# State-space blocks: order of the softplus chains, of the sums and of the copies, and one buffer moved from h to hc

## The diff under test

BEHIND becomes 2 (was 3), h has 3 buffers (was 4), hc has 3 and db 2 (2 each before). The softplus chain has ten stages in place of eight: GpSimd's difference stays stage 6, its delta x u becomes stage 7, and TensorE's transposes and ScalarE's copy into duT are stages 8 and 9 (both 7 before). The tables place the stages anew, and ScalarE copies Y after step n = 2 of the next group (was n = 3).

```diff
-X_SLOTS, O_SLOTS = 4, 2
+X_SLOTS, B_SLOTS, C_SLOTS = 3, 2, 3
-BEHIND = 3
+BEHIND = 2
-        db = sb("db", [128, O_SLOTS, L])
-        hc = sb("hc", [128, O_SLOTS, L])
+        db = sb("db", [128, B_SLOTS, L])
+        hc = sb("hc", [128, C_SLOTS, L])
-        def chain(b, turned):
-            return (b, 0), (b + 1, 1, 2, 3), (b + 2, 5, 6), (b + 3, 4), (turned, 7)
-        PLAN_3 = planned((("delta", 0), chain(8, 17)), (("delta", 1), chain(19, 28)), (("delta", 2), chain(30, 39)), *NEXT)
-        FIRST_3 = planned((("delta", 1), ((24, 0, 1, 2, 3, 5), (25, 4, 6), (31, 7))),
-                          (("delta", 2), chain(32, 40)), *NEXT)
-        TURN_3 = planned((("turn", 0), ((14, 0), (15, 1))), (("turn", 1), ((25, 0), (26, 1))),
+        PLAN_3 = planned((("delta", 0), ((7, 0), (8, 1, 2, 3), (9, 5, 6), (10, 4), (11, 7), (17, 8, 9))),
+                         (("delta", 1), ((18, 0), (20, 1, 2, 3), (21, 5), (22, 4, 6), (24, 7), (28, 8), (29, 9))),
+                         (("delta", 2), ((30, 0), (31, 1, 2, 3), (32, 5, 6), (33, 4), (34, 7), (39, 9), (40, 8))), *NEXT)
+        FIRST_3 = planned((("delta", 1), ((24, 0, 1, 2, 3, 5), (25, 4, 6), (26, 7), (31, 8, 9))),
+                          (("delta", 2), ((32, 0), (33, 1, 2, 3), (34, 5, 6), (35, 4, 7), (40, 8, 9))), *NEXT)
+        TURN_3 = planned((("turn", 0), ((13, 0), (14, 1))), (("turn", 1), ((25, 0), (26, 1))),
-                         (("delta", 0), ((8, 0, 1, 2, 3), (9, 4, 5, 6), (15, 7))),
-                         (("delta", 1), ((16, 0, 1, 2, 3), (17, 4, 5, 6), (23, 7))))
+                         (("delta", 0), ((8, 0, 1, 2, 3), (9, 4, 5, 6, 7), (15, 8, 9))),
+                         (("delta", 1), ((16, 0, 1, 2, 3), (17, 4, 5, 6, 7), (23, 8, 9))))
...
                         e.tensor_tensor(out=d, in0=d, in1=sp_e[0:P, :], op=ALU.subtract)\
                             .then_inc(delta_done.sem, 1)
+                    if stage == 7:
                         if i == 0:
...
-                    if i >= O_SLOTS:
-                        e.wait_ge(summed.sem, I.at(summed, earlier("O", s, O_SLOTS) + 1))
+                    if i >= C_SLOTS:
+                        e.wait_ge(summed.sem, I.at(summed, earlier("O", s, C_SLOTS) + 1))
...
-                    if n == 3 and g:
+                    if n == 2 and g:
                         evac(g - 1)
```

More of the change, by code:

```diff
@@ L278, in at_start @@
                 bt(0, stage)
-            for stage in range(8):
+            for stage in range(10):
                 delta_of(0, 0, stage)
@@ L313, in count_units @@
                          delta=lambda k, tile, stage: unit(("delta", k, tile), sum_done, k * T + tile + 1)
-                         if stage == 0 else unit(("duT", k, tile), duT_done, k * T + tile + 1) if stage == 7 else None,
+                         if stage == 0 else unit(("duT", k, tile), duT_done, k * T + tile + 1) if stage == 8 else None,
                          turn=lambda k, tile, stage: stage or unit(("turn", tile), turn_done, tile + 1))
@@ L495, in times_b @@
                         e.wait_ge(row_loaded[0][n].sem, row_at(I, k, nh, 0, n))
-                    if i >= O_SLOTS:
-                        e.wait_ge(scan_done.sem, I.at(scan_done, earlier("O", s, O_SLOTS) + 1))
-                    e.tensor_tensor(out=db[0:P, i % O_SLOTS, :], in0=du[0:P, tile, :], in1=bc[0:P, 0, n, :],
+                    if i >= B_SLOTS:
+                        e.wait_ge(scan_done.sem, I.at(scan_done, earlier("O", s, B_SLOTS) + 1))
+                    e.tensor_tensor(out=db[0:P, i % B_SLOTS, :], in0=du[0:P, tile, :], in1=bc[0:P, 0, n, :],
                                     op=ALU.mult).then_inc(mul1_done.sem, 1)
@@ L625, in delta_of @@
                         e.activation(bank2(ST, P), bank2(ST, P), ACT.Ln).then_inc(ln_done.sem, 1)
-                    if stage == 7:
+                    if stage == 9:
                         e.wait_ge(st_full.sem, I.at(st_full, I.unit[("duT", k, tile)] + 1))
@@ L811, in step @@
                     e.wait_ge(mul1_done.sem, I.at(mul1_done, i + 1))
-                    e.tensor_tensor_scan(backward(pair, k), backward(pair, k), backward(db[0:P, i % O_SLOTS, :], k), 0.0,
+                    e.tensor_tensor_scan(backward(pair, k), backward(pair, k), backward(db[0:P, i % B_SLOTS, :], k), 0.0,
                                          ALU.mult, ALU.add).then_inc(scan_done.sem, 1)
@@ L815, in step @@
                         e.wait_ge(row_loaded[1][n].sem, row_at(I, k, nh, 1, n))
-                    if i >= O_SLOTS:
-                        e.wait_ge(summed.sem, I.at(summed, earlier("O", s, O_SLOTS) + 1))
+                    if i >= C_SLOTS:
+                        e.wait_ge(summed.sem, I.at(summed, earlier("O", s, C_SLOTS) + 1))
                     e.wait_ge(scan_done.sem, I.at(scan_done, s + 1))
-                    e.tensor_tensor(out=hc[0:P, i % O_SLOTS, :], in0=pair, in1=bc[0:P, 1, n, :], op=ALU.mult)\
+                    e.tensor_tensor(out=hc[0:P, i % C_SLOTS, :], in0=pair, in1=bc[0:P, 1, n, :], op=ALU.mult)\
                         .then_inc(mul2_done.sem, 1)
@@ L932, in delta_of @@
                         ins.then_inc(st_full.sem, 1)
-                    if stage == 7:
+                    if stage == 8:
                         st_taken(("duT", k, tile))
@@ L996, in sum_up @@
                         e.wait_ge(mul2_done.sem, I.at(mul2_done, upto("O", s + 1)))
-                        src = hc[0:P, upto("O", s) % O_SLOTS, :]
+                        src = hc[0:P, upto("O", s) % C_SLOTS, :]
                     ins = turned_in(lambda c: src[:, 128 * c:128 * c + 128], fresh, last and not final)
```

## The computation

```
delta = softplus(dts @ dt_w + dt_b)                       # per direction, [channels, L]
for each state n:
    h_t = exp(delta_t * A_n) * h_(t-1) + (delta_t * u_t) * B_n,t
    y  += h * C_n
y = y over the four directions + Ds * u;  LayerNorm, gate, projection, MLP   (closing block: LayerNorm)
```

## Where the time went without the edit

| what | value |
|---|---|
| median of 3 runs | 31130.0 us |
| the profiled execution, its time and its span | 31145.76 us, 31143.7 us |
| busy: PE, DVE, ACT, POOL | 23477.2 (75%), 24236.4 (78%), 16378.4 (53%), 19748.6 (63%) us |
| mean granted TensorE clock | 0.872 |
| one scan L807 / L812, one product L819 on DVE | 2.278 / 2.277 / 1.225 us |
| one product L509 / L498 on POOL | 2.360 / 2.363 us |
| exp L678 / copy L630 / copy of Y L662 on ACT, one each around 411 to 422 us | 1.12 / 1.00 / 1.02 us |
| one step's 16 matmuls L961 on PE, as seen from 401 to 421 us | 1.95 to 3.42 us |
| eight transposes L975, four matmuls L930, four L987 on PE, same stretch | 1.04, 2.21, 1.88 us |

### One profiled run, no edit

One profiled execution on the slowest core, in us unless ns is written; L12 is line 12 of the kernel. 1 busy time (PEld: TensorE's weight loads), 2 busy tenths in 40 slices (PEclk: granted clock), 3 DMA queues, 4 the chain that ended last, 5 costly groups with the idle time before them and its releaser, 6 DMA issues.

```text
span 31143.7 us, 403943 instructions
## 1 busy us (share of the span) xinstructions
PE 23477.2 (75%) x145280; PEld 19014.2 (61%) x145280; DVE 24236.4 (78%) x16592; ACT 16378.4 (53%) x23110; POOL 19748.6 (63%) x8397
## 2 busy tenths in 40 slices
PE   7777777777777777777777777777777777777767
PEld 5666566656665666566666666666656666666655
DVE  8777777777777777777777877877777777777778
ACT  5555555555555555555555555555555555555555
POOL 6666666666666666666666666666666666666667
PEclk8888888888888888888888888888888888888878
DMA  2222222121222212222222222222221222212222
GB/s 81 71 74 74 69 74 73 68 78 68 72 74 69 74 69 71 74 70 74 70 73 74 69 72 72 75 74 71 74 76 68 74 72 72 73 67 74 76 81 80
DMA packets 728962, 2272.24 MB, mean 73 GB/s; under 512 B 69665, under 2 KB 227866, under 8 KB 717510
## 3 DMA queue, kind: packets, MB, share of 16 engines
q1 hardware_dynamic: 726774, 2244.22, 21.0%
HBM read 2106.58 MB, written 140.51 MB: 72 GB/s over the span
## 4 chain that ended last, share of the span: by engine, by line
issue 37%; POOL 34%; PE 16%; DVE 7%; ACT 5%; DMA 1%; POOLq 0%; SPq 0%; DVEq 0%; ACTq 0%
POOL db L498 22%; POOL h L509 7%; POOL delta L479 3%; PE ps L1041 3%; PE ps L1047 2%; DVE ps L812 2%; PE ps L930 2%; PE ps L961 2%; PE ps L890 1%; PE ps L975 1%; PE ps L910 1%; PE ps L1028 1%; DVE h L807 1%; DVE delta L797 1%; POOL du L484 1%
## 5 line engine op out<-in xcount | busy, mean ns | idle before, releaser
L961 PE MATMUL ps<-bc,duT 128*128 128x128 f32 (+1 forms) x59392 | 8865.1, 312 | 4756.7 <-DVE h L807 4647.8
L509 POOL TENSOR_TENSOR h<-h,bc 128x1024 f32<-128x1024 f32 (+1 forms) x3712 | 8762.1, 2360 | 4822.6 <-DVE h L807 4822.6
L961 PEld LDWEIGHTS ps<-bc,duT 128*128 128x128 f32 (+1 forms) x59392 | 8197.6, 219 | 5399.2 <-DVE h L807 5248.7
L807 DVE TENSOR_TENSOR_SCAN h<-h,ps 128x1024 f32<-128x1024 f32 (+1 forms) x3712 | 8456.4, 2278 | 1094.0 <-PE ps L961 739.4
L812 DVE TENSOR_TENSOR_SCAN ps<-ps,db 128x1024 f32<-128x1024 f32 (+1 forms) x3712 | 8451.2, 2277 | 684.3 <-POOL db L498 681.9
L498 POOL TENSOR_TENSOR db<-du,bc 128x1024 f32<-128x1024 f32 (+1 forms) x3712 | 8772.1, 2363 | 6.6 <-POOL du L484 6.6
L678 ACT ACTIVATE ps<-delta,A 128x1024 f32<-128x1024 f32 (+1 forms) x3712 | 4143.6, 1116 | 8368.1 <-DVE hc L819 8364.3
L819 DVE TENSOR_TENSOR hc<-ps,bc 128x1024 f32<-128x1024 f32 (+1 forms) x3712 | 4545.9, 1225 | 929.5 <-PE ps L975 531.0
L678 ACT ACTIVATE h<-delta,A 128x1024 f32<-128x1024 f32 (+1 forms) x3712 | 4215.8, 1136 | 0.0
L975 PE MATMUL ps<-ident,h 128*128 128x128 f32 (+1 forms) x29696 | 4120.3, 285 | 96.4 <-POOL h L509 96.4
L975 PEld LDWEIGHTS ps<-ident,h 128*128 128x128 f32 (+1 forms) x29696 | 3627.5, 150 | 722.4 <-issue 608.7
(11 more groups left out here) (91 smaller groups left out, 16928.6 us busy)
## 6 DMA issues: line engine op xcount, KB each, us to landing
bc<-rows_parked SPq DMA_DIRECT2D x3456, 512.0 KB, 4.9
bc<-rows_parked SPq DMA_DIRECT2D x384, 384.0 KB, 4.8
z_parked<-bc SPq DMA_DIRECT2D x36, 1536.0 KB, 5.1
bc<-z_parked SPq DMA_DIRECT2D x36, 1536.0 KB, 8.1
x_between<-bc SPq DMA_DIRECT2D x72, 768.0 KB, 5.6
bc<-x_between SPq DMA_DIRECT2D x40, 768.0 KB, 4.9
x_next<-x_between SPq DMA_DIRECT2D x36, 768.0 KB, 4.7
rows_parked<-bcr SPq DMA_DIRECT2D x160, 128.0 KB, 5.1
```

The source lines that it names most:

```text
L509: e.tensor_tensor(out=h_, in0=h_, in1=bc[0:P, 1, n, :], op=ALU.mult).then_inc(mulc_done.sem, 1)
L807: e.tensor_tensor_scan(backward(h_, k), backward(h_, k), backward(pair, k), 0.0, ALU.mult, ALU.add).then_inc(scan_done.sem, 1)
L961: ins = e.matmul(ps[0:P, 2 * (s % 2) + c // 4, 128 * (c % 4):128 * (c % 4) + 128], duT[:, tile, 128 * c:128 * c + P], bc[:, 0, n, 128 * c: ...
```

## On the chip

The kernel now needs 2.8% more time.

| what | before | changed |
|---|---|---|
| median | 31127.4 us | 31990.2 us (31963.8 to 31999.7) |
| ratio, 95% interval | 1 | 1.0275 (1.0257 to 1.0292) |
| span of the profiled execution | 31143.7 us | 31993.7 us |

The account below looks back on a forecast made before the run. VectorE was taken to set the pace in the scans, so gains come from its waits. 31130 - 310 (db) - 130 (hc) + 170 (third tile) + 120 (copy of Y) = 30980 us, range 30550 to 31400.

Parts of the forecast that it names:

- Late db: GpSimd's softplus operations in different periods make db about 0.8 us late instead of 1.6, 388 times: 310 us saved.
- The third hc buffer: At VectorE's wait for a free hc (531 us): most moves to L807, a quarter counted as gain, 130 us.
- The copy of Y in TensorE's path: TensorE waits for ScalarE's copy at 928 group ends, 8.9 us where 9.2 are free; late at slow products: 120 us charged.
- The second tile: Its delta product's wait on TensorE for ScalarE's copy of duT: said to exist already and stay, no cost charged.
- The third tile: Its delta product waits on TensorE for ScalarE's later duT copy: 1.6 us in three directions of 36 images, 170 us lost.
- the strongest way to slower: Copy of Y in TensorE's path costs 0.9 us at each of 928 group ends: 31690 us; slower given 0.28.

Follow-up runs that it names:

- the split alone: The kernel before with only GpSimd's delta x u set two positions behind the difference (3-tile images, the second tile's to 23): 30439.7 us, ratio 0.9776.

## Looking back

### Why the prediction was wrong

The time was forecast at 30980 us, slightly faster; it is 31990 us, 2.75% slower than the 31127 us before. Below, a position is a place in the PLAN tables (48 for each of the four directions of an image), and 17 to 20 or 27 to 30 stand for VectorE's idle time there in one image, over the second to fourth direction.

**The main cause** is the place of two pieces of softplus work in TensorE's list. TensorE works in order and does such work two steps ahead of the other engines. The second tile's delta product was put at position 18, where it waits for ScalarE's copy of position 17, and the second tile's transposes at 28, where GpSimd, whose product stands at 24, has not made their input. Behind each stands the scaled product (duT times the diagonal of B) for the next scan. VectorE's idle time at positions 17 to 20 rose from 11.3 to 23.2 us per image and at 27 to 30 from 3.2 to 18.5. Putting the first back to 19 alone gave 31545 us (445 us back), moving the transposes to 29 as well gave 31144 us, the level of before (ratio 1.0004, 0.9995 to 1.0014).

The tables alone show it too. With the old buffers and the old order of sums, the new tables took 31458 us. With the same buffers and order, and the old tables but for GpSimd's delta x u set apart from its difference, the kernel took 30440 us, with the second tile's product at 19 and its delta x u at 23. The difference is 1018 us. Positions 17 to 20 (16.0 against 5.2 us per image) and 27 to 30 (21.1 against 1.7) make 30.2 us per image, 1087 us in 36, so they cover it. The tables differ at a few other positions as well.

What the two places do not explain: with both mended the kernel is level with before, and still 704 us slower than with the split alone. The buffers, the order of sums and the early copy of Y, which cost 229 us on the old tables, are in that, and so is the third tile's stall (positions 27 to 30 idle 9.5 us per image there, 1.7 with the split alone). No run tells these apart.

**Late db: right in kind, too small.** The forecast was that GpSimd's two operations in different periods make db late by 0.8 instead of 1.6 us, 310 us in all. The waits for db fell from 682 to 260 us, 422 us. Done alone, without the rest of the change, the split was worth 699 us (30440 us, ratio 0.9776): besides 494 us at db it took 212 us of waits for exp away. In the third direction it also spared TensorE a pause of 2.8 us before the product at position 18, and the half speed that followed it; how much of the 212 us is owed to that was not measured. The forecast counted a GpSimd delay only where VectorE waits for GpSimd.

**The third hc buffer: right that it moves waits, wrong on where to.** The wait for hc (531 us) went to zero. The forecast said that most of it moves to the next scan's wait for TensorE's product, kept 130 us as gain and took 120 us for the copy of Y one step earlier, about nothing together. It read this from a place in the kernel before where hc waited 2.27 us and the next scan 2.96 us more. The lines around that place say otherwise:

```profile
579.82 2.67 PE L961 MATMUL ps<-bc,duT 128*128 128x128 f32 x16
580.06 1.02 ACT L662 ACTIVATE yT<-ps 128x1024 f32<-128x1024 f32 x1 [4.89 <-PE ps L975]
...
580.98 1.11 ACT L614 ACTIVATE sp_e<-ps,vc 128x1024 f32<-128x1024 f32 x1
581.98 1.12 ACT L615 ACTIVATE delta<-ps,vc 128x1024 f32<-128x1024 f32 x1
...
582.97 1.16 ACT L678 ACTIVATE h<-delta,A 128x1024 f32<-128x1024 f32 x1
```

TensorE's product was done at 582.49, and the scan began at 584.25, behind the exp, which stood in ScalarE's list behind the copy of Y and two softplus operations. On the old tables, buffers, order of sums and early copy cost 229 us (31356 us): of the 871 us of waits that went, 270 turned up at TensorE's product and 777 at the exp of the scan in PSUM. ScalarE's list has the copy of Y, which waits for a late sum, ahead of that exp. The runs do not tell the third buffer's share from that of the early copy.

**The copy of Y in TensorE's path: undersized.** The forecast added up 8.9 us of work where 9.2 were free, so that TensorE would wait only where its product is slow. In the changed kernel it waits for the copy at 666 of the 928 group ends, 728 us in all, where it never did before:

```profile
PE ps L987 <- ACT yT L662: 660.5, 584, 2.1
```

The other 67.0 us stand before a sum. Little of it reaches the time: with the same waits on the old tables (737 us) the kernel lost 229 us, all other effects of buffers and order included.

**The second tile: the step that failed.** The forecast said that the second tile "has such a stall already and keeps it", and put it at nothing. It had none: at 19 TensorE waited for the copy in none of 108 chains; at 18 it waits in all 108, 3.58, 3.29 and 1.80 us on average in the three directions. At 19 the delta product stands behind the scaled product that the next scan needs; at 18 it stands ahead, and its wait becomes VectorE's. The 11.3 us that VectorE idled at 17 to 20 before came from other waits; now it idles 23.2. In the fourth direction of one image, with TensorE at full clock after a pause of 1.72 us, VectorE waited 2.13 us, near the 1.6 us estimated for the third tile's product in the same situation; in its third, after a pause of 3.39 us, TensorE ran at half clock and the wait was 6.44 us. In all it is 11.9 us per image more, 430 us in 36 images.

The Trainium skill, page "TensorE: Matmul & The Clock Gate", section "Architectural detail: the array is 16× 32×32, not 1× 128×128", says that TensorE's queue may pull weight loads ahead of running matmuls while the other engines' queues are strictly first in, first out. The trace agrees as far as it goes: the weight loads of the scaled product began 0.2 us before its matmuls (434.93 and 435.14 us), but no matmul passed the waiting delta product.

The Trainium skill, page "TensorE: Matmul & The Clock Gate", section "HAM oscillation — how this bites in real kernels", describes matmul bursts between waits that start at the slow clock again each time, for waits on DMA. The trace shows slow starts behind waits on ScalarE's copy (granted clock 0.51 from 429 to 439 us, after a pause of 3.39 us) and on GpSimd (0.51 from 471.5 to 476.5 us, after 4.38 us), but not behind every wait: after 1.72 us it was 1.00 over the same work, from 592 to 599 us.

Half speed as such is not what was added. Over the 36 full images, scaled products of over 2.8 us became fewer, 564 of 3456 against 834 before, and TensorE's busy time stayed (23449 and 23477 us). What changed is that the pause and the slow work now stand ahead of a product that VectorE waits for.

**The third tile: mechanism right, hidden.** Its product at 30 was to wait 1.6 us for the copy at 29, 170 us in all. In the changed kernel neither TensorE's product nor the scan at 30 waits. With the transposes moved to 29, and the stall at 28 gone with that, it came up: TensorE stood 0.97, 1.62 and 1.17 us on average for the copy, and the scan at 30 waited 2.7 and 1.9 us in two of the three directions. That the stall at 28 hid it by giving ScalarE time is our reading of this.

**The transposes at 28: missed.** The forecast followed the delta product and not the transposes. The list had GpSimd's product moved from 21 to 24 and the transposes left at 28, which TensorE reaches at step 26; GpSimd's product ends 7.9 to 8.4 us after the end of scan 24, behind its two products of that step. That is 15.3 us per image. With the product at 23 it ended 1.1 to 1.6 us after that scan, and TensorE did not wait.

**The range**, 30550 to 31400 us, left out even the 31690 us that the forecast itself named as the strongest way to slower, the copy of Y at all 928 group ends. That time was nearer than the forecast, but the loss does not lie there: positions 17 to 20 and 27 to 30 have 27.2 us per image of the increase, more than the 21.2 us of the sum, as late db gives 13.3 back.

### What to carry to other kernels

Where an engine does side work ahead of the others, hold every such piece against the step at which its input is made and against what stands behind it in the same list: one place earlier or later (18 or 19, 28 or 29) was worth 445 and 401 us here. Look in the trace before calling a stall one that is there already: this one was there in 0 of 108 cases. Cost a wait of TensorE also with half-speed work after it: 2.1 us at one place was 6.4 at another, with a pause 1.7 us longer. And when a change bundles several moves, time them apart: one of these was worth 2.2% alone, and the bundle lost 2.75%.

### What the runs showed of the hardware

A mended stall can bring the half speed down on another product: with only the transposes moved, the scan at 18 of the fourth direction went from 2.31 to 6.19 us of waiting, though nothing near it was changed. TensorE's pause there grew from 1.80 to 3.24 us, and the slow product moved from position 16 to 18. That made the same move worth 117 us alone and 401 us with the other.

Slow products follow pauses, but the length of the pause does not settle it. In the kernel before, the product at 18 of the third direction was slow in 36 of 36 images after 2.82 us on average, and the one at 28 of the second direction in 5 of 36 after 2.95 us. What else decides was not isolated.
